# A four-block transformer kernel: two projections of batch 0 moved to steps 8 and 9, fewer row maxima placed ahead of batch 1's projections, and the expert weights' splits shared by two engines from attention unit 13

### Which function is being tuned?

```python
x = x + ln(lora_block(ln(x)))        # A: 4-bit weights with low-rank updates, gate/up/down products
x = x + ln(router_block(ln(x)))      # B: base product plus sparsemax-weighted low-rank experts
x = x + ln(attention(ln(x)))         # C: 32 query heads of 16, one key/value head, alibi, causal
x = x + ln(top2_experts(ln(x)))      # D: relu(x @ W_e + b_e), 8 experts, mean of the top two

# attention: qkv = h @ Wqkv;  k and v are one head of 16, q is 32 heads
scores = q . k * scale + alibi
probs = softmax(where(causal, scores, -1e30))
attn = probs @ v;  return attn @ Wo
```

### Which lines change?

The fourth query product of batch 0 goes from step 6 to the start of step 8, the value product from step 7 to the start of step 9. A semaphore of its own tells when the last query rows have come back; only heads 24 and up of tile 0 wait for it. Step 9 has room for 6 groups of maxima instead of 16, so that every later group moves back by ten places: the last one (tile 7) from unit 28 to the second place of unit 31. The store and reload of tile 1's maxima comes one projection later in the queue. Experts 0 to 5 are split from unit 13 to unit 34 instead of 28 to 36; their high halves go from VectorE to ScalarE, behind the exponentials of the unit before; the loads of experts 2 to 5 are put behind the reloads of tiles 5 and 6. ScalarE copies a tile's negated maxima after each half of a unit instead of after both. The counters of the mean offsets, one semaphore for each tile, become one semaphore for all (left out below).

```diff
@@ -312,8 +312,9 @@
         proj = [[("k", b)] + [("q", j, b) for j in range(KC)] + [("v", b)] for b in range(HF)]
         rings_p = [Ring(S, "proj0", banks(5, 1), proj[0]), Ring(S, "proj1", banks(4, 2), proj[1])]
         proj_split = [key for p in proj for key in p if key[0] != "v"]
-        proj_at = {(6, i): [proj[0][i]] for i in range(5)}
-        proj_at[7, 0] = [proj[0][5]]
+        proj_at = {(6, i): [proj[0][i]] for i in range(4)}
+        proj_at[TT, 0] = [proj[0][4]]
+        proj_at[TT + 1, 0] = [proj[0][5]]
 
 
         def max_heads(tt):
@@ -332,7 +333,7 @@
             return 2 * units[u][0] + units[u][1]
 
         max_groups = [(tt, h) for tt in range(TT) for h in range(0, HEADS, max_heads(tt))]
-        places = [((TT, i), 2) for i in range(1, 5)] + [((TT + 1, i), 4 if i == 4 else 3) for i in range(5)]
+        places = [((TT, i), 2) for i in range(1, 5)] + [((TT + 1, 0), 2), ((TT + 1, 1), 4)]
         places += [(("p", i), 6) for i in range(len(proj[1]))]
         places += [(("u", u, i), 1) for u in range(NU) for i in range(4)]
         max_at, turn_at, max_tiles = {}, {}, []
@@ -389,7 +390,7 @@
         NW = len(pieces) - NE
         N_EARLY = 5
         early_piece_at = {59: [0], 60: [1, 2], 62: [3], 63: [4]}
-        split_at = {28: [0], 30: [1], 32: [2], 33: [3], 35: [4], 36: [5]}
+        split_at = {13: [0], 17: [1], 23: [2], 27: [3], 31: [4], 34: [5]}
 
         def stage(i):
 
@@ -576,9 +577,10 @@
                         sp.dma_start(KX[row:row + HD, tokens], k_dram[half][:, tokens]).then_inc(S(f"qx{b}"), 16)
                     return
                 j = key[1]
+                late = key == ("q", KC - 1, 0)
                 for row, half in ((16, 1), (32, 0), (48, 0), (64, 1)):
                     src = q_dram[half][P * j:P * j + P, tokens].rearrange("(h d) t -> d h t", d=HD)
-                    sp.dma_start(QX[row:row + HD, 8 * j:8 * j + 8, tokens], src).then_inc(S(f"qx{b}"), 16)
+                    sp.dma_start(QX[row:row + HD, 8 * j:8 * j + 8, tokens], src).then_inc(S("qx0_last" if late else f"qx{b}"), 16)
 
             with nc.allow_non_contiguous_dma(reason="rows of 1 KiB"):
                 for b in range(HF):
@@ -596,7 +598,7 @@
                             sp.dma_start(dst, QK_OUT[i % 2][half][0:HD if key[0] == "k" else P]).then_inc(S(f"qk_out{i % 2}"), 16)
                         if n:
                             qk_load(mine[n - 1])
-                        if n == 1 and b:
+                        if n == 2 and b:
                             minus_max_rows(1)
                     qk_load(mine[-1])
                     if b == 0:
@@ -605,10 +607,12 @@
                 load_piece(NW + 1)
                 for tt in range(2, TT):
                     minus_max_rows(tt)
+                    for e in {5: (2,), 6: (3, 4, 5)}.get(tt, ()):
+                        load_piece(NW + e)
                     if tt == 4:
                         rings_p[1].wait_full(sp, ("v", 1))
                         sp.dma_start(BEB, broadcast(I["b_e"], P)).then_inc(S("b_e_in"), 16)
-            for i in range(NW + 2, NW + NE):
+            for i in range(NW + 6, NW + NE):
                 load_piece(i)
             for tt in range(TT):
                 sp.wait_ge(S("Dx_new"), tt + 1)
@@ -809,6 +813,14 @@
                 take_projection(key)
                 minus_max_all(("p", i))
 
+            def expert_high(e):
+                slot, loaded, count, _ = stage(NW + e)
+                act.wait_ge(loaded, 16 * count)
+                if e == 0:
+                    act.wait_ge(S("qk_out0"), 32 * (len(proj_split) // 2))
+                    act.wait_ge(S("qk_out1"), 32 * (len(proj_split) // 2))
+                high(EW[e][0], slot.rearrange("p (k d) -> p k d", k=KC), WSCALE, S("expert_high"))
+
             def a_high(tt):
                 ring = tail_ring(("aT", tt))
                 ring.wait_full(act, ("aT", tt))
@@ -825,16 +837,13 @@
                     ring_sc.wait_full(act, key)
                     nc.scalar.activation(PT4[:, u % 2, 2 * half:2 * half + 2, :], ring_sc.at(key),
                                          ACT.Exp).then_inc(ring_sc.free(key), 1)
-                for i in range(4):
-                    minus_max_all(("u", u, i))
+                    for i in (2 * half, 2 * half + 1):
+                        minus_max_all(("u", u, i))
+                for e in split_at.get(u + 1, []):
+                    expert_high(e)
                 if u == LEAD_AT:
                     for t in range(LEAD):
                         a_high(t)
-
-            def expert_high(e):
-                slot, loaded, count, _ = stage(NW + e)
-                act.wait_ge(loaded, 16 * count)
-                high(EW[e][0], slot.rearrange("p (k d) -> p k d", k=KC), WSCALE, S("expert_high_act"))
 
             deviation("C", "y", 0, EPS * WSCALE ** 2)
             a_high(LEAD)
...
@@ -1070,11 +1083,7 @@
                 if e == NE - 2:
                     ring_sc.wait_full(dve, (NU - 1, 1))
                 w = slot.rearrange("p (k d) -> p k d", k=KC)
-                if e >= NE - 2:
-                    dve.wait_ge(S("expert_high_act"), e - NE + 3)
-                else:
-                    V.tensor_scalar(EW[e][0], w, WSCALE, None, ALU.mult).then_inc(S("expert_high"), 1)
-                    dve.wait_ge(S("expert_high"), e + 1)
+                dve.wait_ge(S("expert_high"), e + 1)
                 low(EW[e][1], w, WSCALE, EW[e][0], S("piece"))
 
             for i in range(N_EARLY, NW):
...
@@ -1517,7 +1526,9 @@
                     pe.wait_ge(S("masks"), 3)
                     ring_d.wait_all_free(pe)
                 if h == 0 and tt % 4 == 0:
-                    pe.wait_ge(S(f"qx{b}"), 16 * ((2, 1)[b] + 4 + 16))
+                    pe.wait_ge(S(f"qx{b}"), 16 * ((2, 1)[b] + 4 + (12, 16)[b]))
+                if tt == 0 and h == 24:
+                    pe.wait_ge(S("qx0_last"), 16 * 4)
                 ring = max_ring(key)
                 ring.wait_free(pe, key)
                 for i in range(g):
```

More of the change, by code:

```diff
@@ L896, in residual @@
                                        op0=ALU.mult, op1=ALU.add).then_inc(sig, 1)
+            off_at = {}
             def offset(s, tt):
-                i = "ABCD".index(s)
-                if i:
-                    dve.wait_ge(S(f"off{tt}"), i)
+                added = off_at.get(tt)
+                off_at["all"] = off_at.get("all", 0) + 1
+                off_at[tt] = off_at["all"]
+                if added:
+                    dve.wait_ge(S("off"), added)
                     V.scalar_tensor_tensor(out=OFF[:, tt, :], in0=MV[s, "y"][:, tt % 2, 0:1], scalar=RS[s, "y"][:, tt % 2, :],
-                                           in1=OFF[:, tt, :], op0=ALU.mult, op1=ALU.add).then_inc(S(f"off{tt}"), 1)
+                                           in1=OFF[:, tt, :], op0=ALU.mult, op1=ALU.add).then_inc(S("off"), 1)
                 else:
                     V.tensor_tensor(OFF[:, tt, :], MV[s, "y"][:, tt % 2, 0:1], RS[s, "y"][:, tt % 2, :],
-                                    ALU.mult).then_inc(S(f"off{tt}"), 1)
+                                    ALU.mult).then_inc(S("off"), 1)
             def ln_in(s, tt, xn, ring, key):
@@ L1296, in last @@
                 dve.wait_ge(S("Dyn"), tt + 1)
-                dve.wait_ge(S(f"off{tt}"), 4)
+                dve.wait_ge(S("off"), off_at[tt])
                 V.tensor_scalar(X[:, tt, :], X[:, tt, :], OFF[:, tt, :], None, ALU.subtract).then_inc(S("Dx_new"), 1)
```

### Where does the old version spend its time?

The page is one execution under the profiler, slowest core; times in us unless marked ns, Lnnn a source line. Parts: engine busy times, 40 slices in busy tenths (PEclk is TensorE's granted clock), DMA queues, the critical chain, the costliest instruction groups (busy, mean ns, idle before and its releaser), DMA issues.

```text
span 806.1 us, 10554 instructions
## 1 busy us (share of the span) xinstructions
PE 732.6 (91%) x4046; PEld 345.6 (43%) x4046; DVE 608.2 (75%) x1070; ACT 419.2 (52%) x574; POOL 5.6 (1%) x18
## 2 busy tenths in 40 slices
PE   0459999999999999999779899999899999999996
PEld 0324444444444555554545335333235444444442
DVE  7987989999986666554688676767868787666866
ACT  6998999999985311111101454654563333222422
POOL 0100000000000000000000000000000000000000
PEclk9969999999999999999869999999999999999998
DMA  9961312221441302008022902000250000000000
GB/s 327 265 149 52 106 66 73 85 79 53 127 149 64 135 1 28 1 19 142 3 28 53 212 4 107 2 2 1 106 209 1 1 14 14 13 1 14 14 14 26
DMA packets 22937, 55.59 MB, mean 69 GB/s; under 512 B 4312, under 2 KB 11800, under 8 KB 20616
## 3 DMA queue, kind: packets, MB, share of 16 engines
q1 hardware_dynamic: 22312, 51.89, 22.7%
q0 software_dynamic: 576, 3.03, 1.5%
HBM read 49.38 MB, written 5.54 MB: 68 GB/s over the span
## 4 chain that ended last, share of the span: by engine, by line
PE 77%; DVE 10%; ACT 9%; issue 2%; DMA 2%; SPq 0%; DVEq 0%; ACTq 0%
PE psum L1357 41%; PE psum L1566 9%; ACT arena L663 6%; PE psum L1648 4%; PE psum L1525 4%; PE psum L1489 3%; DVE arena L1133 3%; PE psum L1633 3%; PE psum L1608 3%; ACT arena L649 2%; PE psum L1348 2%; PE psum L1526 1%; PE psum L1635 1%; DVE arena L1197 1%; PE psum L1656 1%
## 5 line engine op out<-in xcount | busy, mean ns | idle before, releaser
L1357 PE MATMUL psum<-arena 128*128 128x512 f16 (+3 forms) x1984 | 383.8, 352 | 1.7 <-DVE arena L919 1.6
L1357 PEld LDWEIGHTS psum<-arena 128*128 128x128 f16 x1984 | 178.2, 98 | 201.6 <-issue 2.6
L663 ACT ACTIVATE arena<-arena 128x1024 f32<-128x1024 f32 x174 | 171.1, 1059 | 5.4 <-DVE arena L937 5.2
L1133 DVE TENSOR_REDUCE arena<-psum 128x1 f32<-128x512 f32 (+3 forms) x176 | 107.7, 638 | 41.9 <-PE psum L1526 40.3
L826 ACT ACTIVATE arena<-psum 128x1024 f32<-128x1024 f32 x80 | 80.5, 1022 | 73.4 <-PE psum L1635 36.9
L649 ACT ACTIVATE arena<-psum 128x512 f16<-128x512 f32 (+1 forms) x74 | 39.8, 567 | 128.7 <-PE psum L1348 53.0
L919 DVE SCALAR_TENSOR_TENSOR arena<-psum,arena 128x512 f16<-128x512 f32 (+1 forms) x74 | 46.0, 642 | 70.8 <-ACT arena L649 70.6
L1525 PE MATMUL psum<-arena 80*128 80x128 f16 (+3 forms) x256 | 72.4, 323 | 10.0 <-DVE arena L1133 7.9
L868 ACT ACTIVATE arena<-arena 128x512 f32<-128x512 f32 x64 | 45.5, 720 | 60.8 <-DVE arena L1280 60.6
L1566 PE MATMUL psum<-arena 128*128 128x512 f16 (+1 forms) x370 | 74.0, 351 | 0.0
L1633 PE MATMUL psum<-arena 80*128 80x512 f16 x160 | 58.2, 384 | 2.5 <-DVE arena L1133 2.1
(11 more groups left out here) (103 smaller groups left out, 659.1 us busy)
## 6 DMA issues: line engine op xcount, KB each, us to landing
arena<-in_w_e SPq DMA_DIRECT2D x8, 1024.0 KB, 4.8
arena<-in_codes_gu SPq DMA_DIRECT2D x14, 512.0 KB, 4.3
arena<-in_codes_attn SPq DMA_DIRECT2D x8, 512.0 KB, 11.3
arena<-in_x SPq DMA_DIRECT2D x4, 1024.0 KB, 7.3
arena<-q_half SPq DMA_DIRECT2D x32, 128.0 KB, 5.2
arena<-in_codes_down SPq DMA_DIRECT2D x7, 512.0 KB, 4.9
arena<-in_scales_down SPq DMA_DIRECT2D x14, 256.0 KB
q_half<-arena SPq DMA_DIRECT2D x16, 128.0 KB, 2.0
```

The costliest lines, as they stand in the source:

```text
L663: nc.scalar.activation(WB[n % 8], WB[n % 8], ACT.Prelu, bias=bias, scale=scale, alpha=slope).then_inc(S("line"), 1)
L1133: V.tensor_reduce(MX[:, tt, h:h + g], ring.at(key)[:, 0:g * w].rearrange("p (g w) -> p g w", g=g), AX_X, ALU.max).then_inc(ring.free(key), 1)
L1357: ins = mm(dst, l, r, start=(i == 0), stop=(i == len(pairs) - 1))
```

### How fast was the old version?

| quantity | before |
|---|---|
| time, median of 3 runs | 806.41 us (806.18 to 806.51) |
| the profiled execution: own time / span | 807.9 us / 806.1 us |
| busy share of TensorE, VectorE, ScalarE | 91%, 75%, 52% |
| steps 8 and 9 (380 to 420 us): TensorE, VectorE busy | 28.8, 29.0 of 40 us |
| granted TensorE clock, share of full, at 380 to 400, 400 to 410, 410 to 420, 420 to 430 us | 0.83, 0.94, 0.50, 0.71 |
| units without maxima (580 to 600 us): TensorE, VectorE, ScalarE busy | 17.6, 17.9, 12.6 of 20 us |
| negated maxima, a store or a reload: issue to landing | median 1.9 us |
| row maximum of 128x512 on VectorE | 0.69 us |
| an expert's high half on VectorE, its low half | 1.22 us, 2.29 us |

### What did the forecast say?

TensorE was taken to set the pace in steps 6 and 7, VectorE in steps 8 and 9, TensorE with its two-bank VectorE exchange in the units; 806.4 - 13.5 + 7.5 = 800.4 us, between 794 and 806.

### Faster or slower?

The edit cost 1.1% of the run time.

| | before | after |
|---|---|---|
| median of 4 runs | 806.46 us (806.18 to 807.88) | 817.39 us (812.99 to 818.21) |
| the profiled execution: own time / span | 807.9 / 806.1 us | 818.2 / 816.4 us |

The ratio over all runs is 1.0114 (95% interval 1.0094 to 1.0134): slower by about 9 us by the ratio and 10.9 us by the medians, where 800.4 us was forecast.

A forecast was written before the change was run, and what follows sets the result against it.

The forecast's parts named there:

- The gain in front: Steps 6 to 9, ahead of batch 1's first projection: 4.5, 1 and 8 us won, 13.5 us in all.
- 4.5 forecast for steps 6 and 7: Steps 6 and 7 lose the fourth query product, its wait and the value product: about 5 us, 4.5 counted.
- 1 for the clock: Step 8: the moved query product may keep TensorE's clock up through transposes and scores at half speed, 1 us gained.
- 8 for step 9: Step 9: VectorE empties ten groups of maxima fewer, 0.7 to 0.8 us each, so 8 of 12.6 us go.
- the moved product free in step 8: Step 8: the query product fits into the 4.9 us in which TensorE waits.
- the case for the other side: Splits stall four units by 2 us each, unit 32's wait drops the clock, q's return holds step 8: 809 us; slower 0.09.
- The costs behind: Behind step 9: 9 us of costs, less 1.5 us relief of VectorE at the units' end, 7.5 us net.
- The reload of tile 7's maxima: Just ahead of unit 32: store and reload of 1.9 us each, some 2 us covered, a stall of about 3 us.
- The splits among maxima: Units: 2.3 us splits on VectorE among maxima, TensorE only about half a unit ahead; 1 us more than at old place.
- The groups moved into units 29 to 31: Units 29 to 31 get the ten groups of maxima taken from step 9: about 4 us for 2.5 units.
- The relief of VectorE near the end: Units' end: ScalarE's high halves take 1.5 us off VectorE.
- The shift of the maxima: Ten groups from step 9 to units 29 to 31: 8 us gained, about 4 us unit time and 3 us stall lost.

### Why was the prediction wrong?

**The outcome.** The kernel became slower by 1.1%, 817.4 us against 806.5. The largest single cause is the order of transfers on the sync queue: the program stores a query product before it reloads the one ahead of it, so that moving the fourth product to step 8 held back the third as well. TensorE waited 6.66 us in step 8 for rows that before had long been there. With only the third product's reload put in front of that store, the kernel took 807.9 us, equal to before (ratio 0.9995). The second cause is that the last row maxima, moved back by ten places, came just ahead of the eight units that need them: with the last group in unit 30 instead of 31 the kernel took 811.6 us, ratio 1.0037 instead of 1.0114. The two corrections were not tried together; if their 9.6 and 6.2 us add, about 801.6 us would be left, an estimate.

**The gain in front: 13.5 us forecast, 5.0 us measured.** Without the held reload the single terms come out: with that reload put in front batch 1's first projection came 13.4 us earlier than before, 4.3 us of it ahead of step 8's transposes (4.5 forecast for steps 6 and 7), 0.8 from there to step 8's next down product (1 for the clock) and 8.3 behind (8 for step 9). The query product did fit into a wait of TensorE. The step that failed was to call the moved product free in step 8 because TensorE had idle time there. What the runs showed in its place is a wait of 6.66 us in step 8 for the rows of the third product, whose reload the program holds back behind the fourth's store. The forecast gave the moved product's return through DRAM a place only in the case for the other side, and the third product's none. A semaphore of its own lets all heads but the last eight go ahead, which looks as if the transfer were taken off the path; but the loop that feeds the queue couples each reload to the store of the next product, and that loop stands unchanged in the diff.

The Trainium skill, "DMA: Bandwidth & Descriptors", section "Rules for kernel authors", advises to issue a DMA early and wait on its semaphore late. The runs agree: the third product's reload, issued at about 371 instead of 391 us, was worth 9.6 us.

**The costs behind: 7.5 us net forecast, 15.3 us measured** (from batch 1's first projection to the end 398.5 us against 383.2). Of its terms:

- The reload of tile 7's maxima, ahead of unit 32, was forecast as a stall of 3 us. The stall was 3.56 us, but TensorE then ran at half its clock until about 597 us, through two weighings of 1.94 us instead of 1.06 and three sets of scores of 1.89 us instead of 1.04; the run with the last group one unit earlier puts stall and half clock together at 6.2 us, less what the denser unit 28 took back. The term was mis-sized by the clock behind it.
- The splits among maxima were forecast as 1 us more than at their old place. With the maxima at their old places the new splits cost 1.6 us (811.5 against 809.9 us, with intervals that overlap). That contradicts the term by little, if at all. What was not forecast is that the wait of 1.76 us behind the split of unit 23 can be followed by half clock as well: the stretch around that split took 12.8 us in the profiled execution, against 10.1 in one of the run with the reload in front, with the same wait at full clock, and 8.2 before. A first reading of the trace, that the splits' move was a main cause, fell: putting them back made the kernel slower, 820.8 us, since the old places now lie among shifted maxima.
- The groups moved into units 29 to 31 were counted 4 us. The stretch that ends with unit 30 became 2.3 us longer; unit 31's two groups lie in the stretch of tile 7's wait and were not priced alone.
- Wider groups behind batch 1's projections were counted 1 us; from batch 1's first projection to the first output transpose of the units pass 0.5 us more.
- The relief of VectorE near the end, 1.5 us, doesn't show: the stretch of the last units became 1.2 us longer, and still 0.7 us with the last group in unit 30, where no half clock ran into it (23.5 against 22.8 us).

**The shift of the maxima** was forecast as a net gain, 8 us in step 9 against 4 and 3 us behind. In the profiled executions it starts batch 1 6.5 us earlier, but costs 14.5 us behind (398.5 against 384.0 us); over all runs the kernel was 5.6 us faster with the old places. The run that ends the maxima one unit earlier gets about as low, 811.6 us: without the wait ahead of unit 32 the shift of the other groups neither gains nor loses much.

**What held.** The move of the two projections is a gain where the queue doesn't hold it: alone and with the reload in front it took 804.0 us, 0.6% faster than before. Alone with the old order it lost 0.25%.

### What carries over to other kernels?

When work is moved later, follow its result through every queue it passes, and look for what the same loop ties to it: a software pipeline that reloads item n-1 after storing item n delays n-1 by as much as n. When a producer's places are shifted as one list, look at the last item and at its first consumer, for there the slack is spent, however harmless the shift is elsewhere. Count with a wait of TensorE also the half clock that may follow it.

### What did the runs show of the hardware?

The same wait, 1.76 and 1.77 us behind the same split, was followed by half clock in the kernel after and by full clock in the run with the query reload first. Timeline and window of that run, to be held against those of unit 23 above:

```profile
539.92 0.39 PE L1539 MATMUL psum<-arena 80*128 80x512 f16 x1 [1.77 <-DVE arena L1145]
...
541.53 1.06 PE L1662 MATMUL psum<-arena 128*32 128x512 f32 x8
```

```profile
540.00:545.00 5.00, 4.92 (x30) 1.82 (x30) 4.03 (x8) 2.05 (x2) 0.00 (x0) 1.00 0.52 149
```

The stretch at half clock, granted 0.50 of full, is the 1.2 GHz level, the other 2.4 GHz. In the kernel after it followed TensorE's waits of 2.35 and 6.66 us in step 8, 2.33 us in step 9, 1.76 us at unit 23 and 3.56 us at unit 32. The profiled execution with the reload first took 805.0 us where that kernel's median is 807.9; a clock that falls behind such a wait in some executions only would fit, but it was not shown by a profile of a slower one. The clocks of the single executions point the same way: in that run the two of 805.0 and 805.1 us had a mean granted clock of 0.976 and 0.978, the eight of 807.8 to 808.9 us 0.972 to 0.974; of the kernel after the one of 813.0 us had 0.972, the three of 817.1 to 818.2 us 0.962 to 0.964.
